# A five-convolution kernel: the last layer's bias product moved into other banks and added on GpSimd, with new orders for the start and the end

## What was changed

Bias: for chunks 2 to 13 the bias product is made once, for both pairs of images, during convolution 2 two chunks on, in the other half of PSUM; ScalarE copies it to SBUF, GpSimd adds it to the residual in t2, and VectorE's last pass reads the sum. The other four chunks keep the old product. Start: x is cut into parts of 1 and then 2 rows of all four slots instead of row blocks halved by slots; convolution 0 of chunk c waits for parts up to its own rows only; the copy of the halo row between the bands is gone, and extra small products ("seam") read the row from its own place; TensorE runs products of no use ("keep_warm") ahead of convolutions 0 and 1; in the first chunks VectorE reads out band 1 of convolution 0 and of chunk 1 of convolution 1; the rounding passes of the first parts are interleaved by hand; the small inputs come in one transfer, and each layer's weights have a semaphore of their own. End: the last half of convolution 4 finishes band 0 first and signals it. The tables of the hidden values lie in the buffer that later takes the bias.

```diff
--- before
+++ after
...
-JOBS = [(-1, 2), (2, 5)] + [(4 * c + 1, min(4 * c + 5, HB)) for c in range(1, CHUNKS)]
-PARTS = [(v, h) for v in range(len(JOBS)) for h in range(2)]
-XMAX = 2 * 4 * PITCH
+PARTS = [(0, 1)] + [(r, min(r + 2, HB)) for r in range(1, HB, 2)]
+XMAX = 2 * SLOTS * PITCH
...
+SHARE_FROM, SHARE_TO = 2, CHUNKS - 2
...
+    return SHARE_FROM <= c < SHARE_TO
...
             load(1)
-            sp.dma_start(cst[:], consts).then_inc(consts_landed, 16)
-            sp.dma_start(scl[:], scalars).then_inc(consts_landed, 16)
-            sp.dma_start(ml[:], mlp[:, 0:3]).then_inc(consts_landed, 16)
-            sp.dma_start(b[:], biases).then_inc(consts_landed, 16)
-            sp.dma_start(wm[:], mlp[:, 3:]).then_inc(mlp_landed, 16)
             load(2)
             load(3)
-            sp.dma_start(w[1][:], ws[0]).then_inc(weights_landed, 16)
+            sp.dma_start(cst[:], consts).then_inc(consts_landed, 16)
+            sp.dma_start(w[1][:], ws[0]).then_inc(weights_landed[1], 16)
             load(4)
-            for l in range(2, NCONV):
-                sp.dma_start(w[l][:], ws[l - 1]).then_inc(weights_landed, 16)
             load(5)
+            sp.dma_start(w[2][:], ws[1]).then_inc(weights_landed[2], 16)
             load(6)
+            sp.dma_start(w[3][:], ws[2]).then_inc(weights_landed[3], 16)
             load(7)
+            sp.dma_start(w[4][:], ws[3]).then_inc(weights_landed[4], 16)
...
+            def bias_aside(c):
+                m, j = ORDER[TURN[2, c + 2] - 1]
+                pe.wait_ge(read_out[m], j + 1)
+                pe.wait_ge(read_out_band1[m], j + 1)
+                pe.wait_ge(hid_ready, c + 1)
+                put = psum[:, 1 - TURN[2, c + 2] % 2].rearrange("p g (r w) -> p g r w", w=WB)
+                for band in range(BANDS):
+                    m = lower_blocks(c, band)
+                    for half in range(2):
+                        for quad in range(SLOTS):
+                            odd = quad % 2 ^ flipped(4, band, True)
+                            lanes = slice(HALF * half, HALF * (half + 1))
+                            rows = slice(2 * half, 2 * half + 2)
+                            at = QUAD * quad
+                            rhs = hid[lanes, c % 2, band, odd, rows, 0:m]
+                            if band:
+                                rhs = hid[lanes, c % 2, band, odd, rows, WB - m:][:, :, ::-1]
+                            mm = pe.matmul(put[at:at + QUAD, BANDS * half + band, 0:2, 0:m], wm[lanes, :], rhs,
+                                           start=True, stop=True, skip_group_check=True)
+                mm.then_inc(bias_done, 1)
+            def between(l, i):
+                if l == 4 and not shares_bias(i):
+                    bias(i)
+                if l == 2 and shares_bias(i - 2):
+                    bias_aside(i - 2)
+            def products(l, i, src, window, seam=None):
...
+                last = l == 4 and i == CHUNKS - 1
+                def rounds(end):
+                    if end and last:
+                        return [(0, 0), (1, 0), (0, 1), (1, 1)]
+                    return [(0, 0), (0, 1), (1, 0), (1, 1)]
...
+                        if end and last and (dx, band) == (1, 0):
+                            mm.then_inc(last_band0_done, 1)
...
+                def first_rows():
                     for dx in range(2):
                         for band in range(BANDS):
                             for p in range(2):
                                 for z in range(2):
+                                    lanes = slice(HALF * p, HALF * p + QUAD)
+                                    at = HALF * z + QUAD * flipped(l, band, True)
+                                    mm = pe.matmul(put[at:at + QUAD, 2 * band + p, 0:WB], small_w[lanes, 1 - band, dx],
+                                                   seam(src, lanes, 2 * (1 - band) + z, dx),
+                                                   start=False, stop=False, skip_group_check=True)
+                    return mm
+                def small(begin, end):
+                    if l % 2 == 0 and seam and not begin:
+                        mm = first_rows()
+                        mm.then_inc(seam_done, 1)
+                        pe.wait_ge(seam_done, l // 2 + 1)
...
+            def keep_warm(turn, rounds):
+                put = psum[:, turn % 2]
+                for _ in range(rounds):
+                    for p in range(2):
+                        for z in range(2):
+                            lanes = slice(HALF * p, HALF * (p + 1))
+                            pe.matmul(put[HALF * z:HALF * (z + 1), p, 0:WCOLS], raw[lanes, 0:HALF], raw[lanes, :],
+                                      start=True, stop=True, skip_group_check=True)
 
...
             def conv(l, i):
                 wait_for_banks(l, i, 0)
                 if l == 0:
-                    pe.wait_ge(q_ready, 1 + 2 * (i + 2))
+                    pe.wait_ge(q_ready, 1 + (2 * i + 3))
...
                     c = min(i, CHUNKS - 1)
                     pe.wait_ge(read_out[l - 1], c + 1)
-                    if i == 0:
-                        pe.wait_ge(halo_done[l - 1], 1)
+                    if l == 1 and i == 0:
+                        pe.wait_ge(read_out_band1[0], 1)
...
+                    if shares_bias(i):
+                        pe.wait_ge(bias_read, i - SHARE_FROM + 1)
...
+            pe.wait_ge(w0_landed, 16)
+            pe.wait_ge(q_ready, 3)
+            keep_warm(0, WARM[0])
...
+                    if (l, i) == (1, 0):
+                        pe.wait_ge(b_out_step, 2)
+                        keep_warm(1, WARM[1])
...
-                act.activation(chunk_i(0, c), banks_by_row(0, c), ACT.Identity, bias=b[:, 0:1], scale=1.0
+                act.activation(chunk_i(0, c)[:, 0:2], banks_by_row(0, c)[:, 0:2], ACT.Identity, bias=b[:, 0:1], scale=1.0
                                ).then_inc(read_out[0], 1)
+                if c >= FILLING:
+                    act.activation(chunk_i(0, c)[:, 2:4], banks_by_row(0, c)[:, 2:4], ACT.Identity, bias=b[:, 0:1], scale=1.0
+                                   ).then_inc(read_out_band1[0], 1)
...
-                slots = slice(0, 2 if l == 3 else SLOTS)
-                for off, at, m in pieces(BANK * i - PITCH, n, FLAT_S):
+                slots = slice(0, 2 if l == 3 or i == SHARED else SLOTS)
...
+            def evacuate_bias(c):
+                if not shares_bias(c):
+                    return
+                act.wait_ge(bias_done, c - SHARE_FROM + 1)
+                if c > SHARE_FROM:
+                    act.wait_ge(bias_added, c - SHARE_FROM)
+                put = psum[:, 1 - TURN[2, c + 2] % 2].rearrange("p (h b) (r w) -> p b h r w", b=BANDS, w=WB)
+                for band in range(BANDS):
+                    m = lower_blocks(c, band)
+                    a = act.activation(bias_out[:, band].rearrange("p (h r) w -> p h r w", h=2)[:, :, :, 0:m],
+                                       put[:, band, :, 0:2, 0:m], ACT.Identity, bias=cst[:, C_ZERO:C_ZERO + 1], scale=1.0)
+                a.then_inc(bias_read, 1)
...
+            def evacuate_first(c):
+                dve.wait_ge(conv_done[0], c + 1)
+                dve.tensor_scalar(chunk_i(0, c)[:, 2:4], banks_by_row(0, c)[:, 2:4], b[:, 0:1], None,
+                                  ALU.add).then_inc(read_out_band1[0], 1)
...
-                dve.wait_ge(conv_done[4], c + 1)
+                if shares_bias(c):
+                    dve.wait_ge(bias_added, c - SHARE_FROM + 1)
+                if c < CHUNKS - 1:
+                    dve.wait_ge(conv_done[4], c + 1)
                 o_rows = o[:].rearrange("p n (r w) -> p n r w", w=WB)
                 for n in range(SLOTS):
+                    if c == CHUNKS - 1 and n == 0:
+                        dve.wait_ge(last_band0_done, 1)
+                    if c == CHUNKS - 1 and n == 2:
+                        dve.wait_ge(conv_done[4], CHUNKS)
...
+            clip(5)
+            exponent(5)
+            add(4)
+            dve.wait_ge(consts_landed, 16)
+            evacuate_first(0)
+            subtract(4)
+            place(4)
+            precision(5)
...
-            def halo(l):
-                pool.wait_ge(read_out[l], 1)
-                rows = t_rows[l]
-                for a, c in ((0, 2), (2, 0)):
-                    last = pool.tensor_copy(rows[:, a:a + 2, place_i(-1), 1:PITCH], rows[:, c:c + 2, place_i(0), 1:PITCH])
-                last.then_inc(halo_done[l], 1)
...
+            def add_bias(c):
+                if not shares_bias(c):
+                    return
+                pool.wait_ge(bias_read, c - SHARE_FROM + 1)
+                pool.wait_ge(conv_done[3], c + 2)
+                for n in range(SLOTS):
+                    m = lower_blocks(c, n // 2)
+                    part = chunk_i(2, c)[:, n, :, 0:m]
+                    a = pool.tensor_tensor(part, part, bias_out[:, n // 2, :, 0:m], ALU.add)
```

(241 more changed lines are left out.)

301 lines of the change are left out of this document (176 added, 125 removed).

## What the kernel has to compute

```python
# x: (32, 16, 256, 256) f32; every convolution is 3x3, 16 -> 16 channels, padding 1
xq = positize(x, 8, 1)              # round to 8-bit posits
wq = positize(L0_conv_W, 8, 1)
x = conv(xq, wq) + L0_conv_b                                   # convolution 0
x = conv(relu(conv(x, L1_w1) + b1), L1_w2) + b2 + x            # convolutions 1, 2
x = conv(relu(conv(x, L2_w1) + b1), L2_w2) + b2 + x            # convolutions 3, 4
rel = tril(row - col); pos = maximum(rel.max(-1), |L_multiplier * init_L|)
nd = log(|c * rel| + 1) / (log(|c * pos| + 1) + 1e-6)          # depends on row and column only
bias = relu(nd[..., None] * W1[0] + b1) @ W2 + b2              # 32 hidden, 16 channels
out = x + bias                                                 # the same bias for all images
```

## Where the time went without the edit

| what | before |
| --- | --- |
| time, median of 3 | 474.09 us |
| span of the profiled execution, slowest core | 472.0 us |
| spans of the 8 cores | 469.6 to 472.0 us |
| TensorE busy | 422.7 us (90%) |
| ScalarE busy | 306.6 us (65%) |
| VectorE busy | 281.6 us (60%) |
| GpSimd busy | 75.8 us (16%) |

### Profiler output for the unedited kernel

One profiled execution on the slowest core, in us unless ns is written; L12 is line 12 of the kernel. 1 busy time (PEld: TensorE's weight loads), 2 busy tenths in 40 slices (PEclk: granted clock), 3 DMA queues, 4 the chain that ended last, 5 costly groups with the idle time before them and its releaser, 6 DMA issues.

```text
span 472.0 us, 16850 instructions; the slowest of 8 cores (469.6 to 472.0 us)
## 1 busy us (share of the span) xinstructions
PE 422.7 (90%) x7624; PEld 164.8 (35%) x7624; DVE 281.6 (60%) x514; ACT 306.6 (65%) x469; POOL 75.8 (16%) x154
## 2 busy tenths in 40 slices
PE   0037679799999999999999999999999999999995
PEld 0012223233343334333344333333433334343351
DVE  3996717695677493949485667749393614142524
ACT  6995697998295876768593949587666253334520
POOL 0001022212230004120401033000412040112010
PEclk9999599999999999999999999999999999999999
DMA  8741210000706052331506060605020110202104
GB/s 209 248 132 47 91 46 3 1 3 3 179 5 180 3 99 85 70 113 46 138 21 163 1 181 3 178 5 132 30 90 3 46 48 21 73 10 83 65 30 179
DMA packets 15623, 36.17 MB, mean 77 GB/s; under 512 B 2240, under 2 KB 3008, under 8 KB 15552
## 3 DMA queue, kind: packets, MB, share of 16 engines
q1 hardware_dynamic: 15552, 35.10, 25.6%
HBM read 18.31 MB, written 16.78 MB: 74 GB/s over the span
## 4 chain that ended last, share of the span: by engine, by line
PE 87%; ACT 6%; DVE 2%; issue 2%; DMA 1%; POOL 1%; SPq 0%; ACTq 0%; DVEq 0%; POOLq 0%
PE psum L330 51%; PE psum L348 32%; PE psum L311 4%; ACT sgn L435 1%; ACT low L439 1%; ACT t L472 1%; ACT dist L449 1%; DMA x_in<-in_x 1%; ACT mag L431 1%; DVE o L649 1%; ACT t L484 0%; POOL t L745 0%; DVE t L623 0%; DVE mag L584 0%; DVE big L581 0%
## 5 line engine op out<-in xcount | busy, mean ns | idle before, releaser
L330 PE MATMUL psum<-t,w 64*64 64x512 f32 (+1 forms) x2112 | 234.6, 588 | 1.0 <-POOL t L745 1.0
L348 PE MATMUL psum<-t,w 32*32 32x512 f32 (+2 forms) x4224 | 152.7, 598 | 15.6 <-ACT t L472 6.6
L484 ACT ACTIVATE t<-psum,b 128x2048 f32<-128x2048 f32 (+35 forms) x50 | 53.3, 1098 | 129.4 <-PE psum L330 70.2
L330 PEld LDWEIGHTS psum<-t,w 64*64 64x64 f32 x2112 | 77.6, 133 | 153.4 <-issue 148.9
L348 PEld LDWEIGHTS psum<-t,w 32*32 32x32 f32 x4224 | 68.0, 104 | 88.9 <-issue 63.1
L504 ACT ACTIVATE hid<-logs,ml,norm 128x64 f32<-128x64 f32 (+31 forms) x256 | 89.4, 446 | 5.7 <-PE psum L330 5.7
L719 POOL TENSOR_SCALAR t<-t,cst 128x4 f32<-128x4 f32 (+2 forms) x100 | 34.8, 372 | 291.2 <-ACT t L484 220.6
L649 DVE SCALAR_TENSOR_TENSOR o<-psum,b_out,t 128x256 f32<-128x256 f32 (+31 forms) x126 | 51.4, 480 | 34.1 <-PE psum L330 18.9
L633 DVE SCALAR_TENSOR_TENSOR t<-psum,b,t 128x512 f32<-128x512 f32 x64 | 43.6, 743 | 30.2 <-PE psum L330 15.6
L623 DVE TENSOR_SCALAR t<-psum,b 128x1024 f32<-128x1024 f32 (+17 forms) x25 | 22.2, 912 | 64.5 <-PE psum L330 36.8
L449 ACT ACTIVATE dist<-exps,middle 128x1032 uint16<-128x1032 uint16 (+2 forms) x35 | 38.2, 1092 | 3.0 <-DVE exps L569 3.0
(11 more groups left out here) (40 smaller groups left out, 142.1 us busy)
## 6 DMA issues: line engine op xcount, KB each, us to landing
out<-o SPq DMA_DIRECT2D x64, 256.0 KB, 4.3
x_in<-in_x SPq DMA_DIRECT2D x28, 516.0 KB, 6.6
x_in<-in_x SPq DMA_DIRECT2D x6, 387.0 KB, 6.3
w<-in_w SPq DMA_DIRECT2D x4, 192.0 KB, 7.5
raw<-in_w SPq DMA_DIRECT2D x1, 192.0 KB, 2.5
cst<-in_const SPq DMA_DIRECT2D x1, 130.5 KB, 5.2
scl<-in_scalars SPq DMA_DIRECT2D x1, 1.5 KB, 5.1
ml<-in_mlp SPq DMA_DIRECT2D x1, 1.5 KB, 5.0
```

The costliest lines, as they stand in the source:

```text
L330: mm = pe.matmul(put[HALF * z:HALF * (z + 1), 2 * band + p, lo:lo + n], big_w[lanes, band, dx], cols(src, lanes, 2 * band + z), start=begi ...
L348: mm = pe.matmul(put[at:at + QUAD, 2 * band + p, lo:lo + n], small_w[lanes, band, dx], cols(src, lanes, 2 * band + z), start=begin and dx ...
L484: a = act.activation(t[l][:, slots, PITCH + at:PITCH + at + m], banks(l, i)[:, slots, off:off + m], ACT.Relu, bias=b[:, l:l + 1])
```

## Forecast, written ahead of the run

TensorE, never idle from 85.8 us until its last product, was taken to bound the middle, after a late start with waits. Start, bias, seam and end summed as 474.1 - 12 - 5 + 1.5 - 1.5 = 457.1 us, range 450 to 465.

## Measured

The edit saved 5.8% of the run time.

The changed kernel takes 446.69 us (446.44 to 447.05), the kernel before 474.12 us beside it: a ratio of 0.942, 95% interval 0.9407 to 0.9433, or 27.4 us less. The slowest core's span went from 472.0 to 445.2 us.

What follows compares the result with a forecast made beforehand.

Steps and rivals of the forecast that it cites:

- TensorE bounds the middle: Middle: from 85.8 us on TensorE is never idle until its last product, so it sets the time there.
- The bias, minus 5 us: Chunks 2 to 13: halving the columns of the 1.05 us product gives 6 us over twelve chunks, waits give back about 1.
- the 0.55 or less that was forecast: Bias product per chunk: 32 small products at 17 ns each need not exceed 0.55 us, against 1.05 before.
- A charge of 1 us for waits on the read-out of convolution 0: Middle: read-outs of 2.0 to 2.2 us against a 2.2 us first half on every other chunk give back about 1 us.
- The seam products: Four convolutions: extra small products and the drain before the second half cost about 0.4 us each, plus 1.5 us in sum.
- The end, minus 1.5 us: Last chunk: band 0 is signalled about 1.8 us earlier, so half the results are made beside the products; minus 1.5 us.
- The start, minus 12 us: Start: fewer columns, no halo copy and shorter ScalarE queue start chunk 0 5 us and chunk 2 12 us earlier; minus 12.
- the pace of rounding on VectorE: Start: VectorE's 4.8 us a part becomes the limit, with chunk 2 starting 12 us earlier.
- chunk 0 was to begin 5 us earlier: Start: convolution 1 of chunk 0, at 34.34 us before, was estimated to begin 5 us earlier.
- 13.4 us of products ahead of chunk 2: Start: products between convolution 1 of chunk 1 and of chunk 2 need about 13.4 us at full rate.
- that slow clock: Start: a small half taking 4.08 us instead of 2.2 shows a slower engine beside the waits.
- caught up at 85.82 us: Kernel before: TensorE starts late and waits for rounded parts and read-outs, but has caught up by 85.82 us.

## Afterwards

### Why the prediction missed its range, and what the time came from

The main cause of the 27.4 us is the start of the kernel. Up to the first bias product it is 21.5 us shorter in the slowest core (93.16 against 114.67 us), and the forecast gave it 12. The largest share found for it is the order of work in ScalarE's queue: read-outs that TensorE waits for now stand ahead of rounding passes. With the read-outs of two chunks of convolution 0 put back behind such passes, the changed kernel took 454.0 us instead of 446.7. The other terms of the sum were near what was measured: together they gave 5.0 us and measured 5.3.

- TensorE bounds the middle. Right. The changed kernel's TensorE waits last at 65 us, for 0.2 us, where it waited last at 86 us before, and the middle shrinks only by the work taken out.
- The bias, minus 5 us. Near: with the old product put back in all chunks the kernel took 451.2 us against 446.7, so it is worth 4.5 us. Two parts of the term were off and made up for each other. Per chunk the product takes 0.62 us (138.19 to 138.81) where it took 1.05, and not the 0.55 or less that was forecast. A charge of 1 us for waits on the read-out of convolution 0 stood in the forecast; no such wait appears in the trace. Twelve times 0.43 would be 5.2 us, and 0.6 us of that isn't placed. TensorE never waits for the trip over ScalarE and GpSimd, though GpSimd's four adds take 2.7 to 4.0 us a chunk.
- The seam products (the extra small ones that read the row between the bands), plus 1.5 us, as 0.4 in each of four convolutions. Only the sum may be near: the stretch that holds the one of convolution 4 grew by 0.8 us, twice its share. The others lie inside the start's 21.5 us, and no run takes them out alone.
- The end, minus 1.5 us. Right: 15.99 us went to 14.52 from the last bias product but one.
- The start, minus 12 us. This is the step that failed. It said that the pace of rounding on VectorE, 4.8 us a part, would become the limit and hold chunk 2 to a lead of 12 us. VectorE's pace did not bind there: rounding sets when the first convolution begins, but after it the changed kernel's TensorE waits for a rounded part for 0.3 us in all. Convolution 1 of chunk 2 began at about 52.4 us (the large half of the convolution ahead of it starts at 48.88 and takes 3.5) against 69.49, a lead of 17 us, and the lead at the first bias product was 21.5.
- Within the start, chunk 0 was to begin 5 us earlier, and it did (5.5). That number came out partly by luck. It was laid to fewer columns, to a halo copy of 1.1 us that is gone and to a shorter queue. But 5.1 of the 5.5 us lie ahead of the first convolution (22.06 against 27.15), and in the median core 3.9 us there go back to the order of the rounding passes, to which the forecast gave no term. The forecast's 13.4 us of products ahead of chunk 2 don't follow from its own parts either, which add up to 13.6; its sum doesn't use them.

What did bind before was the order of work in two queues, ScalarE's and VectorE's. The PSUM page of the Trainium skill (PSUM — Partial Sum Buffer, section Engine vs sequencer instructions) says that ScalarE and VectorE run their queues strictly first in, first out; the traces agree, as in the first two cases below a read-out whose input is ready stands behind rounding passes.

First, ScalarE read out convolution 0 of chunks 1 and 2 behind four passes of rounding, 4.0 us. With that order put back into the changed kernel it took 454.0 us instead of 446.7; with the new order alone in the kernel before it took 470.1 us instead of 473.7. The gain is smaller there, and in that run TensorE waited 1.8 us for a rounded part a chunk later, so the kernel before was also short of rounded parts once its read-outs came early. The 7.3 us are more than the delay, since TensorE's granted clock fell: convolution 1 of chunk 1 had a mean granted clock of 0.64 and took 8.5 us after a wait of 5.2 us; at 1.00 it took 6.0 us after a wait of 1.4 us. The forecast named that slow clock and gave it no term of its own.

Second, the start was not over where the forecast ended its account. It called the kernel before caught up at 85.82 us, but TensorE had waited 3.2 us just ahead of that point, for a ScalarE read-out behind a pass that waited for VectorE. With that read-out moved ahead, on top of the two above, the kernel before took 466.75 us, 3.4 us less.

Third, the passes of the first parts. With their plain order put back the changed kernel took 450.4 us, 3.7 us more, and its first convolution started 3.9 us later in the median core, of 5.0 us gained there in all.

Fourth, the products of no use ahead of convolutions 0 and 1, whose results nothing reads. Without them the changed kernel took 449.4 us, 2.7 us more; the forecast gave them nothing.

These four don't add up exactly, as they were measured on two different kernels. Taken at the start of the first bias product and as medians of eight cores they are 7.3, 4.2, 3.8 and 1.8 us, 17.1 of the 23.1 us by which that point came earlier. With the first taken from the kernel before instead (4.1 us) the sum is 13.9. The other 6 to 9 us belong to what was not tried alone: the smaller first parts, VectorE's half of the read-outs, the hidden values of chunk 0 made later, the halo copy gone. How they share it stays open.

### What to carry to other kernels

While a pipeline fills, ask of every read-out what stands ahead of it in its own engine's queue, and follow such a pass to the engine that it waits for; moving three read-outs ahead of passes that could wait was worth 7 us here without changing any work. Read the granted clock behind each wait of TensorE: one of 5.2 us here cost 2.5 us more in the products behind it, one of 1.4 us nothing. Ask what binds next, as the early read-outs alone brought out a wait of 1.8 us for rounding. And take a fill's account up to the last wait that can be found in the trace, not to the point where the busy share looks full.

### What the runs showed of the hardware

- TensorE's clock fell after waits of 5.2 and 6.6 us in the start: the small half of a convolution behind them took 4.08 us, the granted clock was 0.50 for several us and back at 1.00 within that convolution (0.50 and 1.00 are the levels of 1.2 and 2.4 GHz). After waits of 1.4 and 2.7 us it took 2.34 us. The length of the last wait alone doesn't decide it. With two read-outs early in the kernel before, waits of 2.7, 1.8 and 2.0 us one after the other were followed by a small half of 3.21 us at a mean granted clock of 0.68. And a wait of 3.22 us was followed by a small half of 2.35 us in the kernel before, and of 3.13 us in that run.
- At the very start the record of the clock is not to be trusted: it has 1.00 while 32 products of no use took 5.40 us (169 ns each), and 16 of the same took 1.52 us (95 ns each) later in the run with the plain order. The TensorE page of the Trainium skill (TensorE: Matmul & The Clock Gate, section Seeing it yourself) warns that these events have been seen to be unreliable and shouldn't be fully trusted; the durations here bear that out.
- Half the columns cost 0.62 instead of 1.05 us for the same 32 instructions of the bias product, 19 ns each on average instead of 33, so at 33 ns each their number did not yet set the pace.
- A VectorE pass took longer beside GpSimd's work: from 95 us on every full exponent pass that had no GpSimd instruction beside it took 0.43 us, and those beside GpSimd's adds or copies took 0.52 to 0.95. It showed in no wait of TensorE. From the timeline of after:

```profile
139.91 2.87 POOL L1067 TENSOR_TENSOR t<-t,early 128x224 f32<-128x224 f32 x4 [2.47 <-ACT early L624]
139.93 0.89 DVE L757 TENSOR_SCALAR exps<-mag 128x1032 uint16<-128x1032 uint16 x1
```
